# Two-layer recurrence (tanh RNN, then LSTM): TensorE's loop body begins with the first layer's step, nine steps ahead, and the input matmuls are spread over four steps

**Profiler page.** How to read it: one execution, slowest core, us unless ns; L and a number is a source line. 1 busy time by engine, 2 the same in 40 slices (tenths; PEclk the granted TensorE clock), 3 DMA queues, 4 the chain that set the end, 5 groups by cost and what they waited for, 6 DMA issues and landing times.

```text
span 506.8 us, 87083 instructions
## 1 busy us (share of the span) xinstructions
PE 474.1 (94%) x39640; PEld 408.8 (81%) x39640; DVE 379.8 (75%) x3180; ACT 300.4 (59%) x1810; POOL 58.6 (12%) x261
## 2 busy tenths in 40 slices
PE   7489999999999999999999999999999999999997
PEld 3378888888888888888888888888888888888886
DVE  5247778777777777777777887777777777777776
ACT  3236666666666666666666666666666656666655
POOL 2001111111111111111111111111111111111100
PEclk9759999999999999999999999999999999999999
DMA  8200000000000000000000000000000000000000
GB/s 268 118 10 11 16 14 11 17 16 12 14 17 13 11 17 14 11 17 16 12 14 17 14 11 17 16 9 16 17 11 14 17 14 12 16 17 11 13 17 11
DMA packets 29180, 11.62 MB, mean 23 GB/s; under 512 B 28208, under 2 KB 28480, under 8 KB 28736
## 3 DMA queue, kind: packets, MB, share of 16 engines
q1 hardware_dynamic: 28824, 11.06, 8.3%
q10 hardware_dynamic: 296, 0.01, 0.0%
HBM read 6.86 MB, written 2.10 MB: 18 GB/s over the span
## 4 chain that ended last, share of the span: by engine, by line
PE 84%; DVE 8%; issue 3%; ACT 3%; DMA 1%; SPq 0%; ACTq 0%; DVEq 0%
PE gate_acc L450 56%; PE rnn_acc L408 15%; PE x_acc L408 12%; ACT gates L241 3%; DVE terms L321 2%; DVE gate_acc L307 2%; DVE lstm_h L335 1%; DVE bank L326 1%; DMA b_parts<-b_split 1%; DMA biases<-biases_dram 1%; DVE rnn_turned L286 0%; SPq L156 0%; DVE biases L361 0%; DVE b_split L359 0%; ACT rnn_h L235 0%
## 5 line engine op out<-in xcount | busy, mean ns | idle before, releaser
L450 PEld LDWEIGHTS gate_acc<-lstm_h,lstm_wh 128*32 128x32 f32 x32768 | 313.0, 110 | 77.9 <-DVE lstm_h L335 70.1
L450 PE MATMUL gate_acc<-lstm_h,lstm_wh 128*32 128x8 f32 x32768 | 334.8, 179 | 22.9 <-DVE lstm_h L335 17.3
L241 ACT ACTIVATE gates<-gate_acc 128x24 f32<-128x24 f32 x512 | 97.8, 191 | 125.3 <-PE gate_acc L450 92.9
L321 DVE SCALAR_TENSOR_TENSOR terms<-gates 128x16 f32<-128x16 f32 x512 | 89.5, 175 | 93.1 <-ACT gates L241 87.1
L408 PE MATMUL rnn_acc<-rnn_wh,rnn_h 128*8 128x64 f32 (+3 forms) x4224 | 112.3, 224 | 3.0 <-ACT rnn_h L235 2.9
L202 POOL TENSOR_TENSOR x<-x_down,rnn_h 128x16 f32<-128x16 f32 x256 | 57.3, 224 | 431.1 <-DVE y_down L343 321.5
L326 DVE SCALAR_TENSOR_TENSOR bank<-terms 128x8 f32<-128x8 f32 x512 | 89.6, 175 | 9.1
L250 ACT ACTIVATE bank<-bank 128x8 f32<-128x8 f32 x512 | 83.0, 162 | 16.8 <-DVE bank L326 2.0
L335 DVE SCALAR_TENSOR_TENSOR lstm_h<-tanh_o,bank 128x8 f32<-128x8 f32 x512 | 83.3, 163 | 8.8 <-ACT bank L250 0.7
L246 ACT ACTIVATE tanh_o<-gate_acc 128x8 f32<-128x8 f32 x512 | 89.6, 175 | 0.1
L232 ACT ACTIVATE rnn_h<-rnn_turned 128x16 f32<-128x16 f32 x256 | 55.3, 216 | 50.8 <-DVE rnn_turned L286 32.1
(11 more groups left out here) (32 smaller groups left out, 72.7 us busy)
## 6 DMA issues: line engine op xcount, KB each, us to landing
x_mm<-x_dram SPq DMA_DIRECT2D x65, 32.0 KB, 1.7
x_mm<-x SPq DMA_DIRECT2D x64, 32.0 KB, 1.7
y_dram<-y_down SPq DMA_DIRECT2D x64, 32.0 KB, 1.5
x_down<-x_dram SPq DMA_DIRECT2D x1, 1888.0 KB, 7.4
lstm_wx<-lstm_wx_dram SPq DMA_DIRECT2D x1, 1024.0 KB, 7.4
lstm_wh<-lstm_wh_dram SPq DMA_DIRECT2D x1, 1024.0 KB, 9.3
rnn_wx<-rnn_wx_dram SPq DMA_DIRECT2D x1, 256.0 KB, 3.0
rnn_wh<-rnn_wh_dram SPq DMA_DIRECT2D x1, 256.0 KB, 3.3
```

The costliest lines, as they stand in the source:

```text
L241: nc.scalar.activation(gates[k][:, 0:IFG], gate_acc[:, IFG0 + k, 0:IFG * BATCH], TANH, scale=SUM_SCALE) \
L321: nc.vector.scalar_tensor_tensor(out=terms[k][:], in0=gates[k][:, 0:2], scalar=1.0, in1=gates[k][:, 2:4], op0=ALU.add, op1=ALU.mult).then_ ...
L450: last = nc.tensor.matmul(gate_acc[LANES * j:LANES * j + LANES, b, BATCH * i:BATCH * i + BATCH], lstm_wh[:, k, j, LANES * n:LANES * n + LA ...
```

**Old kernel.**

| | before |
|---|---|
| time, median of 3 | 507.85 us |
| time of the profiled execution | 508.6 us |
| span of the profiled execution | 506.8 us |
| PE (matmul) busy | 474.1 us, 94% |
| PEld (weight load) busy | 408.8 us, 81% |
| VectorE (DVE) busy | 379.8 us, 75% |
| ScalarE (ACT) busy | 300.4 us, 59% |
| GpSimd (POOL) busy | 58.6 us, 12% |
| mean granted TensorE clock, share of full speed | 0.979 |

**Computes.**

```python
def step(prev_h, xw):                      # layer 0
    next_h = jnp.tanh(prev_h @ Wh + xw)    # xw = x_t @ Wx + b, Wx and Wh 256 x 256
    return (next_h, next_h)
...
def step(carry, xz_t):                     # layer 1
    prev_h, prev_c = carry
    z = xz_t + prev_h @ Wh                 # xz_t = x_t @ Wx + b, Wx and Wh 256 x 1024
    ai, af, ao, ag = jnp.split(z, 4, axis=1)
    i = jax.nn.sigmoid(ai)
    f = jax.nn.sigmoid(af)
    o = jax.nn.sigmoid(ao)
    g = jnp.tanh(ag)
    next_c = f * prev_c + i * g
    next_h = o * jnp.tanh(next_c)
    return ((next_h, next_c), next_h)
...
x = x + _L0_cond_ref(x, cond_1024, ...)    # the first layer's output is the second's input
x = x + _L1_cond_ref(x, cond_1024, ...)
```

**Patch.** The order of TensorE's body is turned round. In each phase the first layer's step and the input products now come ahead of the LSTM's product. On TensorE the first layer still runs eight steps ahead of the phase that it is written in. The other engines, whose loops are written with the LSTM step first, work nine steps ahead (LEAD). `x1` has three slots in place of two. The LSTM bias goes into phase 1 with the first four column blocks of input half 0. Phase 2 takes the other four blocks of half 0 and two of half 1, and phase 3 the last six of half 1. VectorE's transpose for the first layer always comes after both halves of the hidden state. SyncE's order is kept, a store, the copy into `x1_mm`, the load of `x_mm`.

```diff
-LEAD = 2 * PHASES
+X1_RING = 3
+LEAD = 2 * PHASES + 1
+LEAD_GROUPS = 3
+BIASED = 2 * PHASES
...
@@ SyncE
             for g in range(GROUPS):
                 if g > 0:
                     store(g - 1)
                 load_x1_mm(g + 1)
-                load_x_mm(g + RING + 1)
+                if g + LEAD_GROUPS < GROUPS + LEAD_GROUPS - 1:
+                    load_x_mm(g + LEAD_GROUPS)
...
@@ GpSimd, add_x1
-                if g >= RING:
-                    pool.wait_ge(y_ready, s - RING * PHASES + 1)
+                if g >= X1_RING:
+                    pool.wait_ge(y_ready, s - X1_RING * PHASES + 1)
...
@@ VectorE, each step t
                 make_h(0, t)
-                if t % PHASES > 0:
+                make_h(1, t)
+                if t + 1 < T:
                     rnn_turn(t + LEAD)
-                make_h(1, t)
-                if t % PHASES == 0:
-                    rnn_turn(t + LEAD)
-                if t + 1 < T:
                     put_o(t + 1)
...
@@ TensorE
-            def lstm_input(stationary, k):
-                return turned(x_acc, stationary[:, k], lambda j: lstm_wx[:, k, j])
+            def lstm_input(stationary, k, first=0, end=GATES * F // LANES):
+
+                blocks = slice(LANES * first, LANES * end)
+                return turned(x_acc[:, blocks], stationary[:, k], lambda j: lstm_wx[:, k, j, blocks])
...
             def lstm_step(t, p):
                 pe.wait_ge(lstm_h_ready[0], t + 1)
+                if p == 0:
+                    pe.wait_ge(ifg_put, 1)
...
             def group(g):
                 for p in range(PHASES):
                     t = g * PHASES + p
-                    lstm_step(t, p)
                     if p == 0:
                         pe.wait_ge(x_mm_loaded, g * 16 + 16)
-                    rnn_step(t + LEAD, p + LEAD, x_mm[:] if p == 0 else None)
-                    if p == 0:
+                    rnn_step(t + BIASED, p + BIASED, x_mm[:] if p == 0 else None)
+                    if p == 1:
                         pe.wait_ge(x_sums_ready, g + 1)
                         lstm_bias()
-                    if p == 1:
                         pe.wait_ge(x1_mm_loaded, g * 16 + 16)
-                        lstm_input(x1_mm[:], 0)
+                        lstm_input(x1_mm[:], 0, 0, 4)
                     if p == 2:
-                        lstm_input(x1_mm[:], 1).then_inc(x_acc_ready, 1)
+                        lstm_input(x1_mm[:], 0, 4, 8)
+                        lstm_input(x1_mm[:], 1, 0, 2)
+                    if p == 3:
+                        lstm_input(x1_mm[:], 1, 2, 8).then_inc(x_acc_ready, 1)
+                    lstm_step(t, p)
...
-            for s in range(LEAD):
+            for s in range(BIASED):
```

More of the change, by code:

```diff
@@ L62, in two_layer_program @@
         x1_mm = sbuf("x1_mm", [128, HALVES, LANES])
-        x1 = sbuf("x1", [128, RING, HALVES, LANES])
+        x1 = sbuf("x1", [128, X1_RING, HALVES, LANES])
         rnn_h = sbuf("rnn_h", [128, PHASES, HALVES, LANES])
@@ L131, in two_layer_program @@
         y_ready = sem("y_ready")
-        FIRST_X, NEXT_X = 2, 3 + RING
+        FIRST_X, NEXT_X = LEAD_GROUPS, 3 + LEAD_GROUPS
         def cols(p):
@@ L139, in ring, with x1_ring @@
             return s // PHASES % RING
+        def x1_ring(s):
+            return s // PHASES % X1_RING
         block = ctx.enter_context(nc.Block())
@@ L150, in _ @@
             sp.dma_start(lstm_wh[:], lstm_wh_d).then_inc(lstm_wh_loaded, 16)
-            sp.dma_start(x_mm[:], x[:, RING]).then_inc(x_mm_loaded, 16)
+            sp.dma_start(x_mm[:], x[:, LEAD_GROUPS - 1]).then_inc(x_mm_loaded, 16)
             sp.wait_ge(parts_zeroed, 1)
@@ L166, in load_x1_mm @@
                 sp.wait_ge(x1_ready, min((g + 1) * PHASES, T))
-                sp.dma_start(x1_mm[:], x1[:, g % RING]).then_inc(x1_mm_loaded, 16)
+                sp.dma_start(x1_mm[:], x1[:, g % X1_RING]).then_inc(x1_mm_loaded, 16)
             def load_x_mm(g):
@@ L183, in _ @@
             sp.wait_ge(x1_mm_loaded, 16 * GROUPS)
-            sp.wait_ge(x_mm_loaded, 16 * (GROUPS + 1))
+            sp.wait_ge(x_mm_loaded, 16 * GROUPS)
         @block.gpsimd
@@ L191, in add_x1 @@
                 g, p = s // PHASES, s % PHASES
-                if p == 0 and g == RING:
+                if p == 0 and g == X1_RING:
                     pool.wait_ge(x_acc_ready, 1)
-                if p == 0 and g > RING:
-                    pool.wait_ge(x1_mm_loaded, 16 * (g - RING))
-                if g >= RING:
-                    pool.wait_ge(y_ready, s - RING * PHASES + 1)
+                if p == 0 and g > X1_RING:
+                    pool.wait_ge(x1_mm_loaded, 16 * (g - X1_RING))
+                if g >= X1_RING:
+                    pool.wait_ge(y_ready, s - X1_RING * PHASES + 1)
                 pool.wait_ge(rnn_h_ready, s + 2)
-                nc.gpsimd.tensor_tensor(x1[:, ring(s), :, cols(p)], x_down[:, g, :, cols(p)],
+                nc.gpsimd.tensor_tensor(x1[:, x1_ring(s), :, cols(p)], x_down[:, g, :, cols(p)],
                                         rnn_h[:, (s + 1) % PHASES, :, cols(p + 1)], ALU.add).then_inc(x1_ready, 1)
@@ L230, in rnn_tanh @@
                 z = rnn_z.rearrange("q (k c) -> q k c", c=LANES)[:, :, cols(p)]
-                if s >= LEAD:
+                if s >= BIASED:
                     nc.scalar.activation(rnn_h[:, (s + 1) % PHASES, :, cols(p + 1)], z, TANH).then_inc(rnn_h_ready, 1)
@@ L261, in _ @@
                 c_tanh(1, t)
-                rnn_tanh(t + LEAD)
+                if t + 1 < T:
+                    rnn_tanh(t + LEAD)
         @block.vector
@@ L343, in make_y @@
                 nc.vector.scalar_tensor_tensor(out=y_down[:, r, :, cols(p)], in0=lstm_h[:, (t + 1) % RING], scalar=0.5,
-                                               in1=x1[:, r, :, cols(p)],
+                                               in1=x1[:, x1_ring(t), :, cols(p)],
                                                op0=ALU.mult, op1=ALU.add).then_inc(y_ready, 1)
@@ L430, in rnn_step @@
                         pe.wait_ge(rnn_z_turned, s_reg)
-                    if s >= LEAD:
+                    if s >= BIASED:
                         rnn_bias()
-                    rnn_input(group_x, start=s < LEAD)
+                    rnn_input(group_x, start=s < BIASED)
                 pe.wait_ge(rnn_h_ready, s_reg + 1)
@@ L519, in _ @@
                     pe.wait_ge(rnn_wh_loaded, 16)
-                rnn_step(s, s, x_down[:, 1] if s == PHASES else None)
-                if s < LEAD - 4:
+                rnn_step(s, s, x_down[:, s // PHASES] if s == PHASES else None)
+                if s < LEAD - 5:
                     keep_warm(spare_bank, 3)
-            pe.wait_ge(ifg_put, 1)
             pe.wait_ge(lstm_wh_scaled, len(G_BLOCKS) * HALVES)
```

**Predicted.** The prediction took the recurrent chain to bound the kernel. It summed 507.85 + 78 (wait for x1_mm) + 3 (later transpose) + 1 (extra first-layer step) = 590 us, and took 588, since part of the small delays hides, between 568 and 600.

**Outcome.** Slower: a run takes 26.3% more time than it did.

The changed kernel takes 644.46 us (median of four runs, 636.09 to 651.47), the kernel before 508.33 us in the same comparison. The ratio is 1.263, with a 95% interval of 1.251 to 1.275; it compares fast executions alone and leaves out the one of 651.47 us, the profiled one, which counts as slow. The mean granted TensorE clock was 0.979 in the profiled execution before and 0.897 to 0.935 in the four after.

A forecast was written before the change was run, and what follows sets the result against it.

The forecast's parts named there:

- main mechanism: Before phase 1's LSTM product: TensorE's input products wait for the x1_mm copy, 1.24 us a group, 78 us over 63 groups.
- the stall was priced by its length alone: Wait for x1_mm ahead of phase 1's product: 1.24 us a group, 78 us in all, with no clock term.
- the last phase of a group was left as long as before: Phase 3: interval near 1.83 us, plus only up to 0.05 us a group for VectorE's later turning of x_acc.
- The copy's timing: SyncE's x1_mm copy: delayed an estimated 0.15 us more; input products start near 306.5, phase 1's product near 306.75, not 305.51.
- balancing TensorE's work: TensorE's phases: can win at best the 0.07 us by which phase 0 is longer, about 4 us in all.
- VectorE's later transpose: Last phase: pushes VectorE's turning of x_acc by up to 0.05 us a group, 3 us; also delays the copy 0.15 us.
- the extra first-layer step: Before TensorE's loop: the first layer's extra step costs 1 us.

**Why the prediction's main mechanism held and its sum was too small.**

The forecast was 588 us, between 568 and 600. Measured were 644.46. The direction and the main mechanism held. The sum fell short by 56 us, since two steps failed: the stall was priced by its length alone, with nothing for the clock after it, and the last phase of a group was left as long as before. In what follows a group is one pass of TensorE's loop, and a phase runs from the start of one LSTM product to the start of the next. The kernel before takes 508.4 us and 7.40 us a group.

**The main cause is the copy that is read too early.** The operand of the next group's input products, x1_mm, is filled by a DMA copy. That copy stands in SyncE's queue behind a store that needs the last output of the group before. The change moved the copy's first reader ahead of phase 1's LSTM product, and TensorE then waited 1.3 us for it in each of 63 groups. With the copy issued ahead of the store and nothing else altered, the changed kernel took 530.7 us: 113.7 of the 136 us. With only the reader moved, the kernel before took 595.6 us, 87 us more.

**The copy's timing was nearly right.** The forecast made phase 0 longer by 1.24 us, 3.14 in place of 1.90 us. The trace has 3.20. The copy was issued 1.31 us after phase 0's LSTM product began, in place of 1.03, so it was 0.28 us later where the forecast allowed 0.15: VectorE waited 0.37 us for the first layer's product, which TensorE made late, before it could make the output.

**First failed step: the stall was priced without the clock.** Every row was taken at full clock. After the stall, part of the groups run for some 3.5 us at 1.2 GHz in place of 2.4, and such a group took 10.26 us in place of 9.17. With TensorE kept busy by matmuls of zeros through the same stall, the time was 621.0 us and the granted clock 0.989, so this term is about 23 us. The Trainium skill, "TensorE: Matmul & The Clock Gate", section "HAM oscillation — how this bites in real kernels", tells of a kernel whose waits for DMAs halve its clock again and again. This trace agrees in kind: the weight loads' waits of 1.5 us had half clock after some of them. With only the reader moved in the kernel before, where the waits were mostly about 1 us, there was none after the start.

**Second failed step: the loop's head.** The forecast said that balancing TensorE's work wins little, at best 0.07 us a group, and left the phase-3 interval at 1.83 us. It never asked what the moved work would stand behind. In the kernel before, phase 3 has the least work: behind its LSTM product come only the first layer's 16 matmuls, and then the weight loads sat idle for 0.43 us (0.33 elsewhere) until phase 0's product at 303.61.

```profile
302.90 0.27 PEld L408 LDWEIGHTS rnn_acc<-rnn_wh,rnn_h 128*32 128x32 f32 x16
...
303.39 0.16 DVE L335 SCALAR_TENSOR_TENSOR lstm_h<-tanh_o,bank 128x8 f32<-128x8 f32 x1
```

To read this as a wait for the hidden state was right: its first half was done at 303.55, 0.06 us before the loads began. But about 0.4 us at the loop's head, in which TensorE starts nothing, fitted under the same wait and cost nothing. The change put the first layer's input products and bias behind the head. The head then shows as 0.41 us of "issue" idle, the first-layer work follows it, and phase 3 takes 2.18 us. At 0.35 us in 64 groups that is 22 us, the excess that was left when the copy came first (530.7 against 508.4). Moving the head behind that first-layer work gave back 11.8 us; 0.35 us of idle stayed there. With two groups in a pass, the bias had no idle ahead of it where no head stood, at all 32 such places. That run took 1386.3 us for another reason, the fetching of code, so no run gives the time of this kernel without the head: that it makes the whole 22 us rests on the rows and on the partial gain.

**What did not matter.** The forecast charged VectorE's later transpose with up to 3 us. The first gate terms of phase 3 start 1.01 us after the LSTM product before the change and 1.01 after it, so it cost nothing there. The start was charged with 1 us for the extra first-layer step. The first LSTM product starts at 17.72 in place of 17.01 us, so 0.7.

**The sum as it should have been**: a full-clock group of 9.17 us against 7.40 is 1.77 us, over 64 groups 113 us. With 23 us of half clock this is the 136 us measured. Of the 1.77, phase 0 makes 1.30, phase 3 0.35 and phase 1 0.12. Phase 1's part, 8 us in all, was not foreseen either: its LSTM product's weight loads, right behind the late input products, take 1.30 us in place of 1.19. No run takes it by itself, but with the copy first it was gone.

**What to carry to other kernels.**

When a change moves a reader earlier in one engine's order, follow its operand back through the queue that brings it, with all that stands ahead in that queue: here two orders on SyncE differed by 114 us. Before work is moved into the phase with the most slack, ask whether the loop's head uses that slack, for an idle stretch that ends with a semaphore can hide a second cost under it. Price a new stall of TensorE twice, by its length and by the clock that may follow it: here 23 us with waits of 1.5 us, and nothing with waits of mostly 1 us.

**What the runs showed of the hardware.**

- The head of TensorE's loop shows as 0.41 us of "issue" idle in each pass, in a body of about 1,260 matmuls and weight loads, when work follows it that waits for nothing else. In the kernel before it ran under the wait for the hidden state and did not show.
- A loop body of about 1,260 matmuls and weight loads ran without fetching code again after its first pass. One of twice that size was fetched in every pass: 6.28 MB on an instruction queue in place of 0.10, idle stretches of 1 to 4 us, a clock of 0.507 and 1386.3 us in place of 530.7. The Trainium skill, "Runtime: NRT & Kernel Launch", section "Instruction fetch mechanics", gives TensorE's instruction memory as 2,048 instructions; 1,260 is under that figure and twice as many over it, and the two runs agree. The section also warns that a taken branch whose target isn't in the current window of two pages of 256 instructions has to wait for a fetch. In the shorter loop the trace does not show this: its branch goes back over 1,260 instructions, and the queue moved 0.10 MB in the whole run. The same section says that kernels prefer full unrolling where possible. No run here unrolls the loop fully; unrolling it by two cost 856 us.
- Pauses of TensorE of 1.3 us (1.5 by the weight loads) once in 9.2 us were followed by half clock in part of the groups. Pauses of mostly about 1 us by the weight loads, in groups of 8.8 us, with a few of up to 1.52 among them, were not.
